# Attention that keeps the 31 largest scores of a row: the first count of a row as a sum of hyperbolic tangents, and eight flags loaded at once

## The diff under test

The first count becomes the sum of tanh(8 (z - 1.7)) over the row in place of sign(z - 1.7), where z is the score in deviations from the mean: the activation's scale is now a number per row (`slope`) and its bias a constant (`at_zero`). The three constants with which the count moves the second threshold are new, so that about 24 scores are expected above it (23.3 before). In the check, a flagged pair's eight flags are loaded into registers together instead of one by one, and the loads no longer have bounds, so their assertions are gone.

```diff
 Z = 1.7
-EXPECTED = 22.82
-Z2 = 1.689
-SHRINK = 0.62
+STEEP = 8.0
+EXPECTED = 23.35
+Z2 = 1.676
+SHRINK = 0.78
 BETA = SHRINK / (L * float(np.exp(-Z * Z / 2) / np.sqrt(2 * np.pi)))
 ZERO = Z2 + BETA * (L / 2 - EXPECTED)
...
-        nt0 = sb("nt0", [P, 2, NT * HALF])
+        slope = sb("slope", [P, 2, NT * HALF])
+        at_zero = sb("at_zero", [P, 1])
...
-                nc.scalar.activation(junk[:, :], S[:, score_place(j)[0], :], ACT.Sign, bias=nt0[:, hb, col:col + 1], scale=-1.0,
+                nc.scalar.activation(junk[:, :], S[:, score_place(j)[0], :], ACT.Tanh, bias=at_zero[:, :],
+                                     scale=slope[:, hb, col:col + 1],
                                      accum_out=s0[:, j % 8:j % 8 + 1]).then_inc(cnt0_done, 1)
...
-                some = dve.value_load(flag_i[0:1, c, PAIR:PAIR + 1], min_val=0, max_val=PAIR * P)
+                some = dve.value_load(flag_i[0:1, c, PAIR:PAIR + 1])
                 with dve.If(some > 0):
+                    _, flagged = nc.values_load_multi_w_load_instructions(flag_i[0:1, c, 0:PAIR], engines=(mybir.EngineType.DVE,))
                     for t in range(PAIR):
-                        flagged = dve.value_load(flag_i[0:1, c, t:t + 1], min_val=0, max_val=P)
-                        with dve.If(flagged > 0):
+                        with dve.If(flagged[t] > 0):
                             general((g * PAIR + t) % TILES)
...
+            nc.vector.memset(at_zero[:, :], -STEEP * (ZERO - Z))
...
-                nc.gpsimd.tensor_scalar(nt0[:, hb, :], sd2[:, :], -(ZERO - Z) / 2, None, ALU.mult).then_inc(stat_step, 1)
+                nc.gpsimd.tensor_scalar(slope[:, hb, :], rsd2[:, :], -2.0 * STEEP, None, ALU.mult).then_inc(stat_step, 1)
```

## What the kernel has to compute

```
scores = einsum('bhqd,bhkd->bhqk', Q, K) / sqrt(16)          # 16 x 16 x 512 x 512
thresh = top_k(scores, 31).values[..., -1:]                  # the 31st largest of each row
attn = softmax(where(scores < thresh, -inf, scores))
x = layernorm(x + (attn @ V) @ Wo.T + bo)
x = layernorm(x + (silu(x @ wg.T) * (x @ wu.T)) @ wd.T)      # hidden 768, int32 weights / 127
```

## The kernel as it stood

| what | value |
|---|---|
| median of 3 runs | 3371.53 us (3361.68 to 3378.98) |
| profiled execution | 3364.7 us, span 3362.9 us |
| TensorE matmul busy | 2821.8 us (84%) |
| VectorE busy | 2589.9 us (77%) |
| ScalarE busy | 2415.0 us (72%) |
| GpSimd busy | 2403.0 us (71%) |
| mean granted clock of TensorE | 0.915 |
| chain of waits that ended last | PE 43%, DVE 20%, issue 15%, ACT 11% |

### Profiler output for the unedited kernel

The page is one execution under the profiler, slowest core; times in us unless marked ns, Lnnn a source line. Parts: engine busy times, 40 slices in busy tenths (PEclk is TensorE's granted clock), DMA queues, the critical chain, the costliest instruction groups (busy, mean ns, idle before and its releaser), DMA issues.

```text
span 3362.9 us, 82622 instructions
## 1 busy us (share of the span) xinstructions
PE 2821.8 (84%) x21375; PEld 1520.3 (45%) x21375; DVE 2589.9 (77%) x12517; ACT 2415.0 (72%) x5894; POOL 2403.0 (71%) x1677
## 2 busy tenths in 40 slices
PE   5889999798989898885998999988779876887896
PEld 2344545344444444443544454544435443444454
DVE  4888788787878787777887888887778877777861
ACT  3788788686868777665786888887668865676762
POOL 1787878586778686665877788876668865676782
PEclk7799999898999899897999999998889988888987
DMA  2101011110201111011010111111011110110000
GB/s 81 43 19 45 25 37 24 38 31 17 47 19 40 27 31 36 20 33 23 21 45 24 34 26 46 27 35 34 18 33 27 39 31 17 33 27 24 23 14 7
DMA packets 91166, 102.82 MB, mean 31 GB/s; under 512 B 34513, under 2 KB 52946, under 8 KB 90578
## 3 DMA queue, kind: packets, MB, share of 16 engines
q1 hardware_dynamic: 88544, 93.73, 11.6%
q10 hardware_dynamic: 2034, 2.76, 0.2%
HBM read 20.86 MB, written 8.39 MB: 9 GB/s over the span
## 4 chain that ended last, share of the span: by engine, by line
PE 43%; DVE 20%; issue 15%; ACT 11%; DVEq 4%; POOL 4%; SPq 1%; ACTq 0%; DMA 0%; POOLq 0%
DVE cand L874 7%; PE Y_ps L614 5%; PE bench L684 5%; PE ST_ps L628 5%; PE ctxT_ps L642 4%; PE ST_ps L625 4%; PE bench L678 4%; ACT junk L467 4%; PE Y_ps L611 3%; PE bench L555 3%; PE Y_ps L612 3%; DVEq L956 3%; POOL mask L1105 3%; ACT above L476 3%; DVE S L867 3%
## 5 line engine op out<-in xcount | busy, mean ns | idle before, releaser
L1105 POOL TENSOR_SCALAR mask<-S,thr,mb 128x512 bf16<-128x512 f32 x1024 | 2115.0, 2078 | 43.3 <-POOL mb L1099 24.8
L874 DVE MAX8 cand<-Y_ps 128x8 f32<-128x128 f32 x4096 | 1081.3, 286 | 5.1 <-issue 5.1
L467 ACT ACTIVATE junk<-S,nt 128x512 bf16<-128x512 f32 x1024 | 733.5, 716 | 479.6 <-DVE S L867 476.1
L867 DVE TENSOR_SCALAR_CACHE_REDUCE S<-S_ps,na 128x512 f32<-128x512 f32 x1024 | 759.2, 742 | 274.0 <-PE S_ps L601 222.6
L476 ACT ACTIVATE above<-S,s,steep 128x512 bf16<-128x512 f32 x1024 | 822.3, 803 | 0.0
L611 PE MATMUL Y_ps<-ones_b,nbig 128*128 128x512 bf16 x1024 | 410.6, 401 | 380.6 <-DVE cand L874 359.9
L484 ACT ACTIVATE PT<-ST_ps 128x512 f32<-128x512 f32 x1024 | 595.7, 582 | 180.9 <-PE ST_ps L628 179.5
L1097 POOL TENSOR_SCALAR rbig<-rmax 128x8 f32<-128x8 f32 x128 | 31.0, 242 | 745.6 <-DVEq L961 745.5
L625 PE MATMUL ST_ps<-QS,KS 64*128 64x512 f32 x1024 | 463.2, 452 | 94.1 <-ACT PT L484 90.4
L601 PE MATMUL S_ps<-KS,QS 64*128 64x512 f32 x1024 | 531.6, 519 | 4.2 <-DVE S L867 2.8
L614 PE MATMUL Y_ps<-KS,QS 64*128 64x512 f32 x1024 | 531.2, 519 | 0.0
(11 more groups left out here) (124 smaller groups left out, 3809.5 us busy)
## 6 DMA issues: line engine op xcount, KB each, us to landing
QS<-Qhi SPq DMA_DIRECT2D x512, 32.0 KB, 2.0
KS<-Khi SPq DMA_DIRECT2D x512, 32.0 KB, 2.0
KS<-Klo SPq DMA_DIRECT2D x512, 32.0 KB, 2.0
QS<-Qlo SPq DMA_DIRECT2D x512, 32.0 KB, 2.0
xTs<-in_xT SPq DMA_DIRECT2D x17, 512.0 KB, 3.7
xs<-in_x SPq DMA_DIRECT2D x16, 512.0 KB, 4.0
out<-xs SPq DMA_DIRECT2D x16, 512.0 KB, 2.9
hT<-in_wgT ACTq DMA_DIRECT2D x1, 768.0 KB
```

The source lines that it names most:

```text
L467: nc.scalar.activation(junk[:, :], S[:, score_place(j)[0], :], ACT.Sign, bias=nt0[:, hb, col:col + 1], scale=-1.0, accum_out=s0[:, j % 8:j ...
L867: nc.vector.tensor_scalar(S[:, at, :], S_ps[n % 2][:, :], na[:, hb, col:col + 1], None, ALU.add, op1=ALU.max, accum_out=rmax[:, n % RING:n ...
L874: mx = nc.vector.max(cand[:, j % CANDS, i, :], Y_ps[j % 2][:, i * BW:(i + 1) * BW])
L1105: nc.gpsimd.tensor_scalar(mask[:, h % MASKS, t, :], S[:, score_place(j)[0], :], thr[:, r:r + 1], mb[:, r:r + 1], ALU.is_lt, op1=ALU.add).t ...
```

## Forecast, written ahead of the run

The prediction took a ring of engines a few tiles deep, broken by the fallback, to bound the kernel. It summed 3371.5 - 14 x 12.8 (calls) - 10 x 1.5 (flag loads) = 3177 us, and predicted 3175 us, range 3085 to 3290.

## Timing with the edit

The edit saved 7.8% of the run time.

The changed kernel took 3108.65 us (median of four runs, 3103.19 to 3112.85), beside 3369.41 us for the kernel before: a ratio of 0.922 (95% interval 0.920 to 0.925), 261 us less. The fallback, which ran 24 times, now runs 4 times.

The account below looks back on a forecast made before the run.

Parts of the forecast that it names:

- a ring of engines: Engines a few tiles deep that bound the kernel where the change acts; a batch with no fallback runs in 181 to 185 us.
- (2855 - 14 x 183) / 23: Price of a fallback call: fourteen batches, 2855 us with 23 calls, less 183 us per quiet batch; put at 12.8 us.
- 10 calls (4 to 19): Estimated fallback calls left after the change, from 24; 14 fewer at 12.8 us each.
- hidden candidates: Fallback rows where a block of 128 hides a candidate; estimated to be most of about 24 flagged rows in 131,072.
- rows over 30: Rows that fall back because the second count leaves over 30 scores; aiming at 24 was said to make more of them.
- The argument's part on the aim: In the second threshold, aiming at 24 rather than 23.3 leaves fewer hidden candidates but more rows over 30.
- strongest way to be slower: In the fallback, the narrow spread doesn't come, rows over 30 grow, calls rise to 32: 3474 us; slower given 0.08.
- 1.5 us a flagged pair: In the check, saving from loading eight flags at once, for flagged pairs alone; 10 x 1.5 us in the sum.
- a tanh of 596 ns: In the first count's activation, tanh replaces sign at 716 ns, its table already loaded; counted as small, no cost in the sum.

## Review

### Why the prediction was right in its sum and wrong in three of its terms

Here a call is one exact search of the fallback, for one tile of 128 rows; a check is VectorE's reading of the flags of eight tiles (a pair of heads), 128 times in the kernel; the old loads read flags one by one with bounds, the new ones eight at once without.

- **The main cause: fewer calls of the exact fallback, 4 where there were 24.** The prediction said that each call stops a ring of engines and costs 12.8 us of the end, read from the lengths of batches with none to five calls (its own figures, (2855 - 14 x 183) / 23, give 12.7). With the branch to the fallback kept but never taken, the kernel before took 3076.8 us in place of 3363.4, which is 11.9 us for each of 24 calls. The cost lies on the path through VectorE, as was said: in the trace of before, a check that leads to one call takes 13.2 us from its load to its signal and most that find nothing take 1.2, a difference of 12.0. VectorE's own instructions in a call are 5.2 us; it idles 75.5 us ahead of the calls and 87.8 us behind them, 6.8 us a call. The granted clock was lower as well, 0.915 with 24 calls and 0.956 without; its share of the 11.9 us wasn't separated. Twenty calls fewer are about 238 us of the 261. That is their price with the old loads; with the new ones, at 8.3 us, the same twenty are 166 us, and the rest goes to the loads. Put in alone, the new loads saved 131 us (3236.4), and the tanh with its constants saved 198 us (3169.3); together it is 261, since the loads are worth less where fewer pairs are flagged.
- **How many calls: right direction, wrong size.** The prediction estimated 10 calls (4 to 19) from the argument that the smoother count narrows the spread and that the new aim trades hidden candidates for rows over 30. There were 4, the low end. The new aim alone, with the sum of signs, gave 65 calls and 3810 us; the tanh with the old aim gave 5 calls and 3118 us (one execution each). So the smoother count, with the constants fitted to it, does it all, and makes the aim at 24 harmless. The argument's part on the aim was wrong for the sum of signs, where the aim at 24 adds 41 calls. The prediction's strongest way to be slower, that rows over 30 grow while the spread stays, fits what the kernel with the aim alone does, though no run counted which of the two kinds of row were flagged. How the fall divides between the tanh and its stronger correction (0.78 in place of 0.62) wasn't run. The six calls fewer than estimated are worth 50 us at 8.3 us a call and 71 us at 11.9, beside the 66 us between forecast and time.
- **The loads: 1.5 us a flagged pair was too little, and checks that find nothing were left out.** With the new loads alone the kernel before took 3236.4 us, 131 us less. Where the fallback was never entered, they saved 40 us (3076.8 to 3037.2), 0.3 us in each of 128 checks; the other 91 us are 4.0 us for each of 23 flagged pairs. The trace of before had most of the latter: eight loads in series at 303 + 183 + 23 ns are 4.1 us, where one load of all eight is 0.6. It had the former as well. These are its longest issue waits of VectorE (total us, times, longest):

```profile
DVE best L887 <- issue: 147.7, 112, 6.4
DVE gtop L937 <- issue: 75.5, 23, 6.8
...
DVE stats L988 <- issue: 25.7, 15, 6.4
```

  The sort (`best`) is as a rule the first work behind a check. Of its 147.7 us, 75.9 us in 21 places stand behind a call; the other 72 us are spread over 91 places, far more than 23 flagged pairs could make, so that most must come from checks that find nothing. The 40 us have two sources that no run separates: the register work and the assertion of the check's own load, 0.2 us in each of 128 checks (26 us of VectorE's sequencer), and the branch over the fallback's code, which is shorter with the new loads.
- **The activation: a cost that the prediction took for nothing.** It compared sign at 716 ns with a tanh of 596 ns and saw that there is one table load; both hold, and no table is loaded more. But that tanh has a fixed scale and no bias column. The new one takes its scale from a column per row, as the second count did already, at 803 ns with sign. ScalarE, busy 72% of the span before and 81% after, paid. Without the fallback and its branch, the sum of signs took 3078.8 us with a scale per row and 3016.0 with a fixed one; with the new loads and the branch never taken, the tanh took 3089.6 us and the sum of signs 3037.2. That is 52 to 63 us given back. The Trainium skill, page "ScalarE: Activation LUTs", section "What ACT_TABLE_LOAD costs", says that every function runs at the same rate and that each pointer operand adds about 93 ns; the 92 ns here, the same for sign and tanh, agree.
- **The sum.** From the runs: 20 calls fewer at 11.9 us, -238; quiet checks, -40; 4 calls at the cheaper price, 4 x 3.6, -14; the scale per row, +52: -240 us, beside -261 measured. The 21 us that are left are not explained; each of the four differences carries an uncertainty of some 8 us or more, and the tanh kernel with its branch never taken varied from 3075 to 3096 us by itself. The forecast of 3175 us fell 66 us long, with the measured 3109 inside its range (3085 to 3290). Its gain from calls was too small by 59 us (179 for 238), that from the loads by 39 (15 for 54), and a cost of 52 was missing: errors of opposite sign, so part of the nearness is luck. The mechanism of the largest term was right, and its price within 1 us a call.

### What to carry to other kernels

Price a rare slow path by the length of the stages that took it beside the stages that didn't, not by its busy time: here 5.2 us of instructions cost 11.9 us, and making it rarer was worth more than making it faster. Then look at what the common path pays to pass it by (issue waits behind the branch), at register work that a bound on a load brings, and at operands that turn from a constant into a column. And tune an aim together with the spread of what it aims: the same constant that was harmless with the smooth count cost 448 us with the coarse one (one execution).

### What the runs showed of the hardware that was not expected

- Passing over the code of a branch isn't free on VectorE. 128 checks cost 61 us more with the branch and the fallback's code behind it than without, where the compare-and-branch itself takes 72 ns in the trace and the load and assertion are in both. A check took 0.6 us without the branch; with it 110 checks took 1.2 us and the other 18 took 2.1 to 3.7. The instruction queue moves less as that code shrinks; the lines of the pages of the kernel with the branch and old loads, then of the one without:

```profile
q14 instruction: 403, 3.30, 0.3%
```

```profile
q14 instruction: 268, 2.20, 0.2%
```

  (packets, MB, share). The new loads, with their branch, move 3.11 MB and cost 21 us in place of 61, but their check also lacks 0.2 us of register work and assertion, so that the smaller code need not be all of it. The checks of 2.1 to 3.7 us are gone with them (the longest takes 1.8), which 0.2 us a check can't explain. That the stall is the fetch of instructions at the branch's target is argued from this, not shown. The Trainium skill, page "Runtime: NRT & Kernel Launch", section "Instruction fetch mechanics", says that a taken branch to a target outside the present two pages makes a fetch before execution goes on; the issue waits of 95.1, 30.1 and 8.7 us behind the checks (old loads, new loads, code gone) fit it.
- A bound on a value loaded into a register costs 183 ns of register work beside its 23 ns assertion, and it lets a test that it makes impossible vanish with its code.
- One load of eight flags took 602 to 606 ns, a load of one flag 303 to 308: twice the time for eight times the registers.
